# Attention in a fused block: the text exponentials read PSUM, one instruction per head with the row maximum as bias

## The chip, the cores and the metric

One Trainium2 chip, one core of it. The number is the device time of one execution in microseconds (us); the median of three runs of the kernel before is 1979.81 us.

## The reference

Images are cut to patches and projected, text rows are put behind them, and the 164 rows of each of the 32 batches go through causal attention with 16 heads of 16, a layer norm before it, and then through a mixture of experts.

```python
h = _L0_tok_ref(x, L0_tok_W)                 # 32 x 36 patch rows
h = jnp.concatenate([h, txt], axis=1)        # 32 x (36 + 128) rows of 256
# attention on layernorm(h):
scores = jnp.einsum('bhqd,bhkd->bhqk', q, k) / jnp.sqrt(jnp.float32(HEAD_DIM))
scores = jnp.where(mask, scores, jnp.float32(NEG))
attn = jax.nn.softmax(scores, axis=-1)
out = jnp.einsum('bhqk,bhkd->bhqd', attn, v)
h = h + out @ Wo.T + bo
h = h + _L0_ffn_ref(_layernorm(h), ...)      # 2 shared and 8 routed experts, top 2
```

## The kernel before

Four stages follow each other: `patch_embed`, `attention`, `router`, `experts`. The change touches `attention` only.

Attention runs in 64 steps, two for each batch `b`: an even and an odd one, each with 8 of the 16 heads (`HG = 8`). Each engine has its own program, written out in order; semaphores tie them together, and no engine takes its instructions in another order than the one in its program. Eight steps are unrolled ahead of a loop of four steps a pass, and a tail of three steps ends the work. Three generations are in flight: in step `s` TensorE makes the scores of `s`, the exponentials are those of `s-1`, and the probabilities of `a = s-2` are transposed and multiplied with the values.

Names: `sc` (`at_scores` in the profile) holds the text-to-text scores of 8 heads, 128 x 1024 numbers in PSUM; `sc_p` (`at_scores_p`) those against the patches. `top` is the row maximum of each head. `e_tt` and `e_p` are the shifted scores and then the exponentials in SBUF, with two buffers each. `turn` (`at_turn`) is the PSUM in which the exponentials are transposed; `eT_tt`, `eT_tp`, `eT_pp` are the transposed ones in a high and a low half of 16 bits: ScalarE writes the high half (`turned_high`, L562) and VectorE, from the same PSUM, the low half (`turned_low`, L671). `back` holds the factor that undoes the scaling of the scores.

In one step the engines do this, in this order (odd steps have the work on the values, even steps the output projection and the next batch's `xn`):

- VectorE: `shift` of step `s-1` (L706 the text scores minus `top`, L707 the patch scores minus `top`), `turned_low` of `eT_tt` twice, values or `oT` low, `qk_low`, the maximum over the patches (L694), `turned_low` of `eT_tp` and `eT_pp`, the maximum over the text (L699, L702), the residual (even steps), `divide` (L715, L719), `x_low` (even steps).
- ScalarE: `turned_high` of `eT_tt` twice, `oT` or values high, `qk_high` (L575), the exponential of `e_tt` in place (L565), `turned_high` of `eT_tp` and `eT_pp`, the exponential of `e_p`, `x_high` (even steps).
- TensorE: transposes of `e_tt` (L454), `turn_o` or the values, queries and keys, patch scores (which wait for `shifted`), transposes of `e_p` (`turn_patches`, L459 and L463, which wait for the second `turned_low`), text scores, output projection (even steps), probabilities times values (wait for the fourth `turned_low`), transposes of the next `xn` (even steps).
- GpSimd: `blocks` (L620), the keys spread to one block per head for the next step, and the normalised rows of a later batch.

Since TensorE's text scores of step `s` stand behind patch scores that wait for `shifted` of `s-1`, `sc` is read out before it is written again.

Of the kernel before, what the change touches and what calls it, by code (L numbers as in the profile page):

```python
# [8 lines left out]
ACT = mybir.ActivationFunctionType  # L9
ALU = mybir.AluOpType  # L10
AX = mybir.AxisListType.X

P = 128
BATCH, CHANNELS, IMAGE, PATCH = 32, 3, 96, 16
GRID = IMAGE // PATCH
NPATCH = GRID * GRID
FLAT = CHANNELS * PATCH * PATCH
TEXT = 128
# [3 lines left out]
HEADS, HD = 16, 16  # L22
HG = P // HD
# [9 lines left out]
def reached(value, n):  # L33

    return not isinstance(value, int) or value >= n
# [153 lines left out]
def attention(nc, A, T, w1s, w2s):  # L189
# [11 lines left out]
    with ExitStack() as ctx:  # L201
# [12 lines left out]
        power, inv_power = sb("attn_power", [P, 4]), sb("attn_inv_power", [P, 4])  # L214
        w_scale, b_scale, back = sb("attn_w_scale", [P, 4]), sb("attn_b_scale", [P, 3]), sb("attn_back", [P, 2])
# [15 lines left out]
        e_tt = [sb(f"e_tt{i}", [P, HG, TEXT]) for i in range(2)]  # L231
        e_p = [sb(f"e_p{i}", [P, 2, HG, HALF]) for i in range(2)]

        top = sb("top", [P, 2, HG])
        eT_tt = sb("eT_tt", [P, 2, HG, P], F16)
# [24 lines left out]
                 "s_done maxed shifted exp_done t_done t_hi t_lo o_done inverted o_ready ot_done ot_hi ot_lo wo_done "  # L260
# [4 lines left out]
        with nc.Block() as block:  # L265
# [48 lines left out]
            def _(dve):  # L314
                n_link = [0]

                def link(ins):
                    ins.then_inc(S["chain"], 1)
                    n_link[0] += 1
                    dve.wait_ge(S["chain"], n_link[0])  # L320
# [20 lines left out]
                dve.scalar_tensor_tensor(back[:, 0:1], power[:, 0:1], HD ** -0.5 / QKV_SCALE ** 2, power[:, 1:2], ALU.mult, ALU.mult)  # L341
                link(dve.scalar_tensor_tensor(back[:, 1:2], power[:, 2:3], 1 / (QKV_SCALE * WO_SCALE), power[:, 3:4], ALU.mult, ALU.mult))
# [52 lines left out]
        def exponents(q):  # L395
            return (e_tt[q][:].rearrange("p h k -> p (h k)"), e_p[q][:].rearrange("p r h k -> p (r h) k")[:, :, 0:NPATCH])
# [18 lines left out]
        with nc.Block() as block:  # L415
            @block.tensor
            def _(pe):
# [87 lines left out]
                def text_scores(q):  # L505
                    for heads in QUADS:
                        pe.matmul(sc[:, heads, :], identb[:], causal[:], start=True, stop=False)
                        product(sc[:, heads, :], lambda a: qk[q][:, 0, a, TXT], lambda c: kbd[q][:, c, heads, TXT], False).then_inc(S["s_done"], 1)

                def step(s, b, u, i, live=True):  # L510
# [22 lines left out]
                    if live:  # L533
                        text_scores(q)
# [23 lines left out]
            def _(act):  # L558
# [5 lines left out]
                def exponential(t):  # L564
                    return act.activation(t, t, ACT.Exp, scale=back[0:t.shape[0], 0:1])  # L565
# [12 lines left out]
                def step(s, b, u, i, live=True):  # L578
                    g, a = u % 2, s - 2
                    lagged = reached(s, 2) and not (isinstance(s, int) and s >= STEPS + 2)  # L580
                    if lagged:
                        turned_high(a, 0)
                        turned_high(a, 1)
# [12 lines left out]
                    exp = reached(s, 1) and (live or u == 0)  # L596
                    if exp:
                        act.wait_ge(S["shifted"], s)
                        exponential(exponents((u + 1) % 2)[0])
# [3 lines left out]
                    if exp:  # L603
                        for t in exponents((u + 1) % 2)[1:]:
                            last = exponential(t)
                        last.then_inc(S["exp_done"], 1)
# [59 lines left out]
            def _(dve):  # L666
# [37 lines left out]
                def shift(s, q):  # L704
                    dve.wait_ge(S["maxed"], 2 * s + 2)
                    dve.tensor_tensor(e_tt[q][:], sc[:], top[:, 0].unsqueeze(2).to_broadcast([P, HG, TEXT]), ALU.subtract)  # L706
                    dve.tensor_tensor(e_p[q][:, :, :, 0:NPATCH], by_patches, top[:].unsqueeze(3).to_broadcast([P, 2, HG, NPATCH]),  # L707
                                      ALU.subtract).then_inc(S["shifted"], 1)
# [1067 lines left out]
```

## Time and profile before

| | |
|---|---|
| median of three runs | 1979.81 us (1979.26 to 1980.16) |
| the profiled execution | 1976.28 us, of it span of the trace 1974.5 us |
| patch embedding and preparation | 0 to about 147 us |
| attention | about 147 to 770 us |
| router | about 770 to 905 us |
| experts | about 905 us to the end |

The page gives each engine's busy time in the whole span and in 40 slices. From 200 to 700 us every slice is alike, since the loop repeats the same pair of steps. The rest is read there: busy time per stretch, the list of who waits for whom, and the instructions in order of time over one pair of steps.

### The profile page before, as it was taken

The page shows a single profiled execution, that of the slowest core. Times are in us where ns is not written, and L with a number is a line of the kernel's source. Part 1 is how long each engine was busy: PE and PEld are TensorE (multiplying, and loading weights), DVE is VectorE, ACT ScalarE, POOL GpSimd, SP SyncE. Part 2 cuts the span into 40 slices and gives each one's busy share as a digit, 9 for nine tenths or more (in the row PEclk, how much of TensorE's full clock was granted, in tenths as well). Part 3 has the DMA queues.
Part 4 walks back from the last instruction along what each step waited for, and adds up shares of the span by engine and source line. Part 5 has one row for each costly group of instructions (what it writes and reads, how often), then busy time and mean ns, then how long its engine had stood idle before and what let it go on. Part 6 is the DMA issues. An engine that isn't in the chain of part 4 may idle for free.

```text
span 1974.5 us, 47443 instructions
## 1 busy us (share of the span) xinstructions
PE 1675.7 (85%) x16147; PEld 1399.3 (71%) x16211; DVE 1356.0 (69%) x2702; ACT 828.5 (42%) x1647; POOL 717.2 (36%) x656
## 2 busy tenths in 40 slices
PE   0729999999999994376999159999999999999987
PEld 0616767767676772365888148888989999999876
DVE  0459889898988985786777057765555555565676
ACT  1005555555555552433443046554444444343422
POOL 0077676776767672542434500000000000000376
PEclk9859999999999996557999679999999999999998
DMA  7630100100010013244665234331111111111365
GB/s 189 199 118 5 44 26 23 43 23 26 23 43 26 23 43 105 92 145 152 210 207 181 88 104 135 123 107 48 48 48 48 48 48 48 48 48 48 111 190 178
DMA packets 124140, 170.86 MB, mean 87 GB/s; under 512 B 11948, under 2 KB 108540, under 8 KB 123868
## 3 DMA queue, kind: packets, MB, share of 16 engines
q1 hardware_dynamic: 114252, 143.34, 22.4%
q0 software_dynamic: 9840, 26.88, 4.3%
q8 instruction: 29, 0.48, 0.1%
q14 instruction: 19, 0.16, 0.0%
HBM read 102.81 MB, written 67.37 MB: 86 GB/s over the span
## 4 chain that ended last, share of the span: by engine, by line
PE 36%; issue 9%; POOL 7%; DMA 1%; DVE 1%; POOLq 0%; ACT 0%; DVEq 0%; ACTq 0%
PE f_ps L1442 6%; PE f_ps L1443 6%; PE f_ps L1444 6%; PE f_y L1456 6%; PE f_y L1455 6%; PE f_y L1454 6%; POOL slot_rows L1688 4%; POOL f_arena L1710 2%; PE f_t L1430 1%; POOL f_sent L1682 1%; DMA f_arena<-y_rows,slot 1%; DMA out_dram<-f_arena 0%; DVE f_arena L1610 0%; DVE w1r L1242 0%; DMA f_sent<-xn_rows 0%
## 5 line engine op out<-in xcount | busy, mean ns | idle before, releaser
L1710 POOL DMA_INDIRECT f_arena<-y_rows,slot x82 | 86.7, 1057 | 731.1 <-DMA y_rows<-f_out 703.3
L620 POOL TENSOR_TENSOR kbd<-qk,head_of 128x1312 f16<-128x1312 f16 x130 | 305.5, 2370 | 121.5 <-DVE qk L670 121.5
L1523 ACT ACTIVATE f_hf<-f_ps,b1T_r,scale_r 128x256 f32<-128x256 f32 x384 | 196.0, 561 | 303.5 <-PE f_ps L1444 303.5
L1523 ACT ACTIVATE f_hf<-f_ps,b1T_s,scale_s 128x256 f32<-128x256 f32 x336 | 171.4, 561 | 242.3 <-PE f_ps L1444 202.3
L1442 PE MATMUL f_ps<-f_xh,w1s 128*128 128x256 f16 x672 | 185.1, 275 | 65.5 <-DVE f_xl L1562 65.5
L1442 PE MATMUL f_ps<-f_xh,w1r 128*128 128x256 f16 x768 | 209.3, 273 | 1.2 <-issue 1.2
L1444 PE MATMUL f_ps<-f_xh,w1r 128*128 128x256 f16 x768 | 209.3, 273 | 0.0
L1454 PE MATMUL f_y<-w2r,f_hh 128*128 x768 | 209.3, 273 | 0.0
L1443 PE MATMUL f_ps<-f_xl,w1r 128*128 128x256 f16 x768 | 209.3, 273 | 0.0
L1455 PE MATMUL f_y<-w2r,f_hh 128*128 x768 | 209.3, 273 | 0.0
L1456 PE MATMUL f_y<-w2r,f_hl 128*128 x768 | 209.3, 273 | 0.0
L1454 PE MATMUL f_y<-w2s,f_hh 128*128 128x256 f16 x672 | 185.8, 276 | 11.1 <-DVE f_sent L1591 5.7
L1455 PE MATMUL f_y<-w2s,f_hh 128*128 128x256 f16 x672 | 185.8, 276 | 0.0
L1456 PE MATMUL f_y<-w2s,f_hl 128*128 128x256 f16 x672 | 185.8, 276 | 0.0
L1443 PE MATMUL f_ps<-f_xl,w1s 128*128 128x256 f16 x672 | 185.1, 275 | 0.0
L1444 PE MATMUL f_ps<-f_xh,w1s 128*128 128x256 f16 x672 | 184.9, 275 | 0.0
L1584 DVE SCALAR_TENSOR_TENSOR f_out<-f_y,scale_r,f_arena 128x256 f32<-128x256 f32 x96 | 42.0, 479 | 171.4 <-PE f_y L1456 167.7
L1571 DVE SCALAR_TENSOR_TENSOR f_hl<-f_hf,scale_r,f_hh 128x512 f16<-128x512 f32 x192 | 144.3, 751 | 6.9
L1571 DVE SCALAR_TENSOR_TENSOR f_hl<-f_hf,scale_s,f_hh 128x512 f16<-128x512 f32 x168 | 126.4, 752 | 6.0
L1569 DVE TENSOR_SCALAR f_hh<-f_hf,scale_r 128x512 f16<-128x512 f32 x192 | 93.4, 486 | 43.2 <-ACT f_hf L1523 39.8
L1442 PEld LDWEIGHTS f_ps<-f_xh,w1s 128*128 128x128 f16 x672 | 66.4, 99 | 74.6 <-issue 64.0
L1569 DVE TENSOR_SCALAR f_hh<-f_hf,scale_s 128x512 f16<-128x512 f32 x168 | 82.8, 493 | 51.4 <-ACT f_hf L1523 49.6
(299 smaller groups left out, 3995.8 us busy)
## 6 DMA issues: line engine op xcount, KB each, us to landing
f_arena<-in_L_ffn_W_r_dram SPq DMA_DIRECT2D x64, 512.0 KB, 4.7
slot_rows<-attn_zeros SPq DMA_DIRECT2D x16, 784.0 KB, 3.3
f_rows<-slot_rows SPq DMA_DIRECT2D x48, 256.0 KB, 2.6
y_rows<-f_out SPq DMA_DIRECT2D x48, 256.0 KB
f_rows<-xn_rows SPq DMA_DIRECT2D x21, 256.0 KB, 5.0
xn_rows<-r_xn SPq DMA_DIRECT2D x41, 128.0 KB, 1.7
base_rows<-r_h SPq DMA_DIRECT2D x41, 128.0 KB, 1.7
f_sent<-xn_rows POOLq DMA_DIRECT2D x41, 128.0 KB, 2.4
```

The source lines that it names most:

```text
L620: last = g.tensor_tensor(kbd[q][:, part], qk[q][:, 1, part].unsqueeze(1).to_broadcast([P, HG, SEQ]), head_of[:].unsqueeze(2).to_broadcast( ...
L1442: pe.matmul(o, w1_at(HI, k, col), xh[:, k, :], start=k == 0, stop=False)
L1443: pe.matmul(o, w1_at(HI, k, col), xl[:, k, :], start=False, stop=False)
L1444: mm = pe.matmul(o, w1_at(LO, k, col), xh[:, k, :], start=False, stop=k == KD - 1)
L1454: pe.matmul(o, hh[q][:, j, col], w2_at(HI, j), start=first and j == 0 and b == 0, stop=False)
L1455: pe.matmul(o, hh[q][:, j, col], w2_at(LO, j), start=False, stop=False)
L1456: mm = pe.matmul(o, hl[q][:, j, col], w2_at(HI, j), start=False, stop=last and j == HJ - 1 and b == BLK - 1)
L1523: last = act.activation(hf[p % 2][:, j2, :], pair[p][:, j2, :], ACT.Gelu, bias=bias_of(2 * p + j2), scale=scale[:, 1:2])
L1569: dve.tensor_scalar(hh[q][:, o, :], hf[p % 2][:], scale[:, 2:3], None, ALU.mult).then_inc(S["staged"], 1)
L1571: dve.scalar_tensor_tensor(hl[q][:, o, :], hf[p % 2][:], scale[:, 2:3], hh[q][:, o, :], ALU.mult, ALU.subtract).then_inc(S["h_ready"], 1)
L1688: g.indirect_dma_start(T["xg"][:, :], bass.IndirectOffsetOnAxis(ap=T["slot"][:, which, t:t + 1], axis=0), sent[:, q], None, bounds_check=N ...
L1710: g.indirect_dma_start(y[q][:, b], None, T["y"][:, :], bass.IndirectOffsetOnAxis(ap=T["slot"][:, which, t:t + 1], axis=0), bounds_check=NT ...
```

## The change

A new small tile `less` (128 x 8, two buffers) takes `top` times the negative of the factor in `back`. VectorE writes it in `shift`, in place of the subtraction over 128 x 1024 text scores. ScalarE then makes the exponentials of the text scores straight from PSUM, one instruction of 128 x 128 for each of the 8 heads, with `less` as bias and `back` as scale, and writes `e_tt`. These eight stand first in ScalarE's step, ahead of `turned_high`; before, the one exponential of `e_tt` stood behind `qk_high`. TensorE's text scores now wait for the last of the eight (`text_exp`). The exponential of the patches stays one instruction and waits for `shifted` itself.

```diff
--- before.py
+++ after.py
@@ -212,6 +212,7 @@
         w = sb("attn_w", [P, 4, 2, KD, D], F16)
         big, big_all = sb("attn_big", [P, 7]), sb("attn_big_all", [P, 7])
         power, inv_power = sb("attn_power", [P, 4]), sb("attn_inv_power", [P, 4])
+        minus_back = sb("attn_minus_back", [P, 1])
         w_scale, b_scale, back = sb("attn_w_scale", [P, 4]), sb("attn_b_scale", [P, 3]), sb("attn_back", [P, 2])
         head_of = sb("head_of", [P, HG], F16)
         one = sb("attn_one", [P, 2 * KD], F16)
@@ -232,6 +233,7 @@
         e_p = [sb(f"e_p{i}", [P, 2, HG, HALF]) for i in range(2)]
 
         top = sb("top", [P, 2, HG])
+        less = [sb(f"less{i}", [P, HG]) for i in range(2)]
         eT_tt = sb("eT_tt", [P, 2, HG, P], F16)
         eT_tp = sb("eT_tp", [P, 2, PAIRS, P], F16)
         eT_pp = sb("eT_pp", [P, 2, PAIRS, NPATCH], F16)
@@ -257,7 +259,7 @@
         zeros = sb("attn_zeros", [P, ZROWS * D // P])
         names = ("rows_in gap_zeroed centred zeroed rest_zeroed shared_in w_turned w_high w_low bn_done eps_done consts_done "
                  "bigs reduced chain xn_ready xt_done x_hi x_lo x_doubled qk_done qk_hi qk_lo kbd_ready v_done v_hi v_lo "
-                 "s_done maxed shifted exp_done t_done t_hi t_lo o_done inverted o_ready ot_done ot_hi ot_lo wo_done "
+                 "s_done maxed less_ready shifted text_exp exp_done t_done t_hi t_lo o_done inverted o_ready ot_done ot_hi ot_lo wo_done "
                  "hb_ready h2_ready").split()
         S = {n: sem(n) for n in names}
         h2_stored = [sem(f"h2_stored{i}") for i in range(2)]
@@ -339,6 +341,7 @@
                 dve.tensor_scalar(b_scale[:], inv_power[:, 0:3], QKV_SCALE, None, ALU.mult)
 
                 dve.scalar_tensor_tensor(back[:, 0:1], power[:, 0:1], HD ** -0.5 / QKV_SCALE ** 2, power[:, 1:2], ALU.mult, ALU.mult)
+                dve.scalar_tensor_tensor(minus_back[:], power[:, 0:1], -(HD ** -0.5) / QKV_SCALE ** 2, power[:, 1:2], ALU.mult, ALU.mult)
                 link(dve.scalar_tensor_tensor(back[:, 1:2], power[:, 2:3], 1 / (QKV_SCALE * WO_SCALE), power[:, 3:4], ALU.mult, ALU.mult))
                 link(dve.tensor_tensor(b_in[:], b_in[:], b_scale[:].unsqueeze(2).to_broadcast([P, 3, KD]), ALU.mult))
                 dve.wait_ge(S["rows_in"], 16)
@@ -392,8 +395,8 @@
             for u in range(3):
                 tail(STEPS + u, BATCH + u // 2, u)
 
-        def exponents(q):
-            return (e_tt[q][:].rearrange("p h k -> p (h k)"), e_p[q][:].rearrange("p r h k -> p (r h) k")[:, :, 0:NPATCH])
+        def patch_exponents(q):
+            return e_p[q][:].rearrange("p r h k -> p (r h) k")[:, :, 0:NPATCH]
 
         def turned(part, n):
 
@@ -502,7 +505,9 @@
                     pe.matmul(out[1], identb[:], causal_p[:].rearrange("p h k -> p (h k)"), start=True, stop=False)
                     product(out[1], lambda a: qk[q][:, 0, a, 0:P], lambda c: kbd[q][:, c, :, PAT], False).then_inc(S["s_done"], 1)
 
-                def text_scores(q):
+                def text_scores(s, q):
+                    if reached(s, 1):
+                        pe.wait_ge(S["text_exp"], s)
                     for heads in QUADS:
                         pe.matmul(sc[:, heads, :], identb[:], causal[:], start=True, stop=False)
                         product(sc[:, heads, :], lambda a: qk[q][:, 0, a, TXT], lambda c: kbd[q][:, c, heads, TXT], False).then_inc(S["s_done"], 1)
@@ -531,7 +536,7 @@
                         pe.wait_ge(S["t_lo"], ROUNDS * a + 2)
                         turn_patches(q)
                     if live:
-                        text_scores(q)
+                        text_scores(s, q)
 
                     if lagged:
                         pe.wait_ge(S["t_lo"], ROUNDS * a + 4)
@@ -561,8 +566,11 @@
                     to, src = turned(HI, n)
                     act.activation(to, src, ACT.Copy, scale=E_SCALE).then_inc(S["t_hi"], 1)
 
-                def exponential(t):
-                    return act.activation(t, t, ACT.Exp, scale=back[0:t.shape[0], 0:1])
+                def exponentials(s, q):
+                    act.wait_ge(S["less_ready"], s + 1)
+                    for h in range(HG):
+                        last = act.activation(e_tt[q][:, h, :], sc[:, h, :], ACT.Exp, bias=less[q][:, h:h + 1], scale=back[:, 0:1])
+                    last.then_inc(S["text_exp"], 1)
 
                 def x_high(b, par):
                     act.wait_ge(S["xt_done"], b + 1)
@@ -578,6 +586,9 @@
                 def step(s, b, u, i, live=True):
                     g, a = u % 2, s - 2
                     lagged = reached(s, 2) and not (isinstance(s, int) and s >= STEPS + 2)
+                    exp = reached(s, 1) and (live or u == 0)
+                    if exp:
+                        exponentials(s - 1, (u + 1) % 2)
                     if lagged:
                         turned_high(a, 0)
                         turned_high(a, 1)
@@ -593,17 +604,13 @@
                         last.then_inc(S["v_hi"], 1)
                     if live:
                         qk_high(s + 1, (u + 1) % 2)
-                    exp = reached(s, 1) and (live or u == 0)
-                    if exp:
-                        act.wait_ge(S["shifted"], s)
-                        exponential(exponents((u + 1) % 2)[0])
                     if lagged:
                         turned_high(a, 2)
                         turned_high(a, 3)
                     if exp:
-                        for t in exponents((u + 1) % 2)[1:]:
-                            last = exponential(t)
-                        last.then_inc(S["exp_done"], 1)
+                        act.wait_ge(S["shifted"], s)
+                        t = patch_exponents((u + 1) % 2)
+                        act.activation(t, t, ACT.Exp, scale=back[:, 0:1]).then_inc(S["exp_done"], 1)
                     if g == 0 and live:
                         x_high(b + 1, (u // 2 + 1) % 2)
 
@@ -703,7 +710,7 @@
 
                 def shift(s, q):
                     dve.wait_ge(S["maxed"], 2 * s + 2)
-                    dve.tensor_tensor(e_tt[q][:], sc[:], top[:, 0].unsqueeze(2).to_broadcast([P, HG, TEXT]), ALU.subtract)
+                    dve.tensor_scalar(less[q][:], top[:, 0], minus_back[:], None, ALU.mult).then_inc(S["less_ready"], 1)
                     dve.tensor_tensor(e_p[q][:, :, :, 0:NPATCH], by_patches, top[:].unsqueeze(3).to_broadcast([P, 2, HG, NPATCH]),
                                       ALU.subtract).then_inc(S["shifted"], 1)
 
```

On ScalarE, one odd step in the steady order, from the high halves of the transposed text exponentials to the exponential of the patches. Before:

```order
L562 ACTIVATE eT_tt<-at_turn 128x512 [waits t_done] x2
L592 ACTIVATE v_t<-at_v 128x16x16 [waits v_done]
L592 ACTIVATE v_p<-at_v 64x8x16 x2
L575 ACTIVATE qk<-at_x,attn_b 128x164 [waits qk_done]
L575 ACTIVATE qk<-at_x,attn_b 128x164
L565 ACTIVATE e_tt<-e_tt,attn_back 128x1024 [waits shifted]
L562 ACTIVATE eT_tp<-at_turn 128x512 [waits t_done]
L562 ACTIVATE eT_pp<-at_turn 128x144 [waits t_done]
L565 ACTIVATE e_p<-e_p,attn_back 128x16x36
```

The same step of the changed kernel:

```order
L572 ACTIVATE e_tt<-at_scores,less,attn_back 128x128 [waits less_ready]
L572 ACTIVATE e_tt<-at_scores,less,attn_back 128x128 x7
L567 ACTIVATE eT_tt<-at_turn 128x512 [waits t_done] x2
L603 ACTIVATE v_t<-at_v 128x16x16 [waits v_done]
L603 ACTIVATE v_p<-at_v 64x8x16 x2
L583 ACTIVATE qk<-at_x,attn_b 128x164 [waits qk_done]
L583 ACTIVATE qk<-at_x,attn_b 128x164
L567 ACTIVATE eT_tp<-at_turn 128x512 [waits t_done]
L567 ACTIVATE eT_pp<-at_turn 128x144 [waits t_done]
L613 ACTIVATE e_p<-e_p,attn_back 128x16x36 [waits shifted]
```

The text exponentials moved from behind `qk` to the head of the step, ahead of both `eT_tt`, and are eight.

On VectorE, the turn of a step, from the last normalised output to the low halves of the transposed text exponentials. Before:

```order
L719 TENSOR_TENSOR attn_o_p<-at_v,inv_p 36x128
L671 SCALAR_TENSOR_TENSOR xT<-at_x,xT 128x2x164 [waits x_hi]
L706 TENSOR_TENSOR e_tt<-at_scores,top 128x1024 [waits maxed]
L707 TENSOR_TENSOR e_p<-at_scores_p,top 128x16x36
L671 SCALAR_TENSOR_TENSOR eT_tt<-at_turn,eT_tt 128x512 [waits t_hi] x2
```

And in the changed kernel:

```order
L726 TENSOR_TENSOR attn_o_p<-at_v,inv_p 36x128
L678 SCALAR_TENSOR_TENSOR xT<-at_x,xT 128x2x164 [waits x_hi]
L713 TENSOR_SCALAR less<-top,attn_minus_back 128x8 [waits maxed]
L714 TENSOR_TENSOR e_p<-at_scores_p,top 128x16x36
L678 SCALAR_TENSOR_TENSOR eT_tt<-at_turn,eT_tt 128x512 [waits t_hi] x2
```

The subtraction of 128 x 1024 is gone and `less` stands in its place; all else is in the same order.

## Rows read from the trace of the kernel before

**Rows 1.** Busy time by stretch: microseconds, busy time of each engine, TensorE's granted clock.

```profile
core 0: us, PE busy (x) PEld busy (x) DVE busy (x) ACT busy (x) POOL busy (x), PEclk, DMA share, GB/s
200.00:700.00 500.00, 483.21 (x5529) 352.07 (x5582) 450.01 (x1042) 270.56 (x575) 357.49 (x287) 1.00 0.08 31
```

**Rows 2.** Who waited for whom, 200 to 700 us: total, times, longest.

```profile
POOL kbd L620 <- DVE qk L670: 100.6, 26, 3.9
DVE inv L715 <- PE at_v L421: 21.6, 52, 0.6
PEld at_turn L459 <- DVE eT_tt L671: 18.4, 52, 0.4
PEld at_v L421 <- DVE eT_pp L671: 17.1, 26, 0.7
```

**Rows 3.** VectorE in order of time, one pair of steps: start, length, instruction, [idle].

```profile
507.46 1.22 DVE L706 TENSOR_TENSOR e_tt<-at_scores,top 128x1024 f32<-128x1024 f32 x1
508.59 0.75 DVE L707 TENSOR_TENSOR e_p<-at_scores_p,top 128x576 f32<-128x576 f32 x1
509.26 1.28 DVE L671 SCALAR_TENSOR_TENSOR eT_tt<-at_turn,eT_tt 128x512 f16<-128x512 f32 x2
...
515.21 0.21 DVE L715 RECIPROCAL inv<-at_v 128x8 f32<-128x8 f32 x1 [0.26 <-PE at_v L421]
...
516.07 1.22 DVE L706 TENSOR_TENSOR e_tt<-at_scores,top 128x1024 f32<-128x1024 f32 x1
...
526.74 1.22 DVE L706 TENSOR_TENSOR e_tt<-at_scores,top 128x1024 f32<-128x1024 f32 x1
```

**Rows 4.** TensorE in order of time, the odd step of that pair.

```profile
510.59 0.66 PE L459 MATMUL at_turn<-ident,e_p 128*128 128x128 f32 x4
...
511.77 0.81 PE L421 MATMUL at_scores<-kbd,qk 128*128 128x512 f16 x3 [0.16 <-issue]
...
513.61 0.77 PE L421 MATMUL at_v<-v_t,eT_tt 128*128 128x17 f16 x24 [0.17 <-DVE eT_pp L671]
...
515.02 1.07 PE L454 MATMUL at_turn<-ident,e_tt 128*128 128x128 f32 x8
```

**Rows 5.** ScalarE in order of time, the same step.

```profile
507.15 1.08 ACT L562 ACTIVATE eT_tt<-at_turn 128x512 f16<-128x512 f32 x2
...
510.34 1.15 ACT L565 ACTIVATE e_tt<-e_tt,attn_back 128x1024 f32<-128x1024 f32 x1
```

**Rows 6.** Instruction groups: line, engine, shapes, count | busy us, mean ns | idle.

```profile
L620 POOL TENSOR_TENSOR kbd<-qk,head_of 128x1312 f16<-128x1312 f16 x130 | 305.5, 2370 | 121.5 <-DVE qk L670 121.5
L1523 ACT ACTIVATE f_hf<-f_ps,b1T_s,scale_s 128x256 f32<-128x256 f32 x336 | 171.4, 561 | 242.3 <-PE f_ps L1444 202.3 <-DVE f_hl L1571 40.1
L562 ACT ACTIVATE eT_tt<-at_turn 128x512 f16<-128x512 f32 x128 | 69.5, 594 | 100.7 <-PE at_turn L454 96.3
L562 ACT ACTIVATE eT_pp<-at_turn 128x144 f16<-128x144 f32 x64 | 18.6, 291 | 0.0
L592 ACT ACTIVATE v_t<-at_v 128x256 f16<-128x256 f32 x32 | 12.4, 387 | 21.5 <-PE at_v L421 21.5
L702 DVE TENSOR_TENSOR top<-top,at_scores_p 128x8 f32<-128x8 f32 x64 | 10.4, 162 | 2.2
```

**Rows 7.** ScalarE in order of time, two activations of the experts in a row.

```profile
1301.57 1.02 ACT L1523 ACTIVATE f_hf<-f_ps,b1T_s,scale_s 128x256 f32<-128x256 f32 x2 [3.53 <-PE f_ps L1444]
```

**Rows 8.** TensorE in order of time: attention's start, its middle and its tail.

```profile
155.98 0.55 PE L421 MATMUL at_scores_p<-kbd,qk 128*128 128x288 f16 x3 [1.76 <-POOL kbd L620]
...
502.68 1.58 PE L421 MATMUL at_turn<-attn_w,attn_oT 128*128 128x256 f16 x12
...
749.04 0.66 PE L459 MATMUL at_turn<-ident,e_p 128*128 128x128 f32 x4 [2.04 <-DVE eT_tt L671]
...
751.33 2.85 PE L421 MATMUL at_turn<-attn_w,attn_oT 128*128 128x256 f16 x12 [1.26 <-DVE eT_pp L671]
```

**Rows 9.** Busy time by stretch, at the start and in the tail of attention.

```profile
152.00:156.00 4.00, 2.24 (x24) 1.83 (x23) 3.81 (x7) 2.39 (x5) 4.00 (x3) 1.00 0.01 2
751.00:755.00 4.00, 3.67 (x40) 2.34 (x41) 1.05 (x4) 0.17 (x1) 0.00 (x0) 0.50 0.00 0
```

## The prediction

> **What bounds the kernel now.** I read the busy time by stretch first. In the 500 us in the middle of attention TensorE is busy 483 us, VectorE 450, ScalarE 271 and GpSimd 357 [rows 1]. So two engines are nearly full and ScalarE is half idle; by shares alone, moving work from VectorE to ScalarE looks cheap. The list of waits corrects this. TensorE waits for VectorE's low halves `eT_tt` in all 52 steps, 18.4 us in total, and for `eT_pp` in 26 of them; VectorE waits for TensorE's attention output in all 52 [rows 2]. Each wait is short, but they close a ring, and a ring is bound by its length and not by any engine's share.
>
> The instructions in order of time show the ring. VectorE starts `shift` at 507.46, ends the second low half at 509.26 + 1.28 = 510.54 [rows 3], and TensorE's transposes of the patches start at 510.59 [rows 4]. Text scores follow at 511.77, the products with the values at 513.61, ended by 515.02 [rows 4]; VectorE's reciprocal starts at 515.21, having idled for just this, and the next `shift` starts at 516.07 [rows 3]. Nothing on this path has slack. Two steps take 526.74 - 507.46 = 19.28 us [rows 3], the odd one 8.61 and the even one 10.67, which has the output projection and the next rows besides.
>
> **The first part: VectorE's work.** It loses 64 subtractions, each of which holds the engine 508.59 - 507.46 = 1.13 us [rows 3], and gets 64 instructions on 128 x 8 numbers. The nearest row, a maximum over 128 x 8, takes 0.16 us [rows 6]. VectorE is freed of about 0.97 us a step, 62 us in all. Whether that is gained depends on what now ends last ahead of the transposes.
>
> **The second part: what one head costs ScalarE.** No row shows an exponential of 128 x 128 from PSUM with bias and scale both read from a tile. The nearest are the experts' activations, PSUM to fp32 in SBUF with both operands from tiles: 0.561 us for 256 columns [rows 6], and two of them in 1.02 us [rows 7], so the second starts 1.02 - 0.56 = 0.46 us after the first; they overlap by 0.10. The price of a column is in the copies, 0.594 us for 512 and 0.387 for 256 [rows 6]: 0.207 / 256 = 0.81 ns, so 128 columns less save 0.104 us. One exponential is 0.457 us, one starts every 0.356, and eight take 7 x 0.356 + 0.457 = 2.95 us, against 1.15 for the one before [rows 5]. Most of the eight is fixed cost, paid eight times. Bounds: if the two operands cost nothing, the copy of 144 columns, 0.291 us [rows 6], less the overlap of 0.10, gives 7 x 0.19 + 0.29 = 1.6 us; if nothing overlaps, 8 x 0.457 = 3.66. I take 2.95, since its row has the same operands and ports.
>
> The Trainium skill (ScalarE: Activation LUTs, What ACT_TABLE_LOAD costs) puts an ACTIVATE at 186 ns plus 0.833 ns a column plus about 93 ns for each pointer operand, with an overlap of about 93 ns. By that, as an estimate, the eight take 3.18 us, and the sum below would be 0.23 x 63 = 14 us more, 2124. For the experts' 256 columns the page gives 585 ns where the trace has 561, so I keep the trace.
>
> **The third part: where the eight stand.** This decides the sign. Before, ScalarE wrote both high halves `eT_tt` at 507.15 to 508.23 [rows 5], under cover of VectorE's `shift` (507.46 to 509.26 [rows 3]), and its exponential ran at 510.34, on nobody's path. Now the eight stand ahead of those high halves, and cannot start until `less` is there, which VectorE writes in the place of the old subtraction, behind `divide` and `x_low`. So ScalarE idles through the end of the step, makes eight exponentials, then the high halves, and only then VectorE can make the low ones. The stretch from the start of `shift` to the second low half is:
>
> - before: 510.54 - 507.46 = 3.08 us, three instructions of VectorE;
> - after: `less` 0.16, passing it on 0.05 (as 510.54 to 510.59 [rows 3, 4]), eight exponentials 2.95, the first high half 0.59 [rows 6], passing on 0.05, two low halves 1.28 [rows 3]: 5.08 us. The second high half and `e_p` minus `top` lie under these.
>
> That is 2.00 us more a step. It applies in every step that has both a shift and transposed probabilities, 63 of them (steps 2 to 64): 126 us. The rest of the ring, from TensorE's transposes of the patches to the next `shift`, keeps its length: `qk`, `eT_tp` and `eT_pp` on ScalarE and VectorE all move with the start of these transposes. VectorE will then idle about 3 us a step ahead of `eT_tt` and the 0.97 us that it was freed of lies in that gap: worth nothing.
>
> **The edits that cost nothing.** TensorE's new wait for `text_exp` stands behind `turn_patches`, which waits for a low half made after the eight; it is always met. The patches' exponential is alone behind its wait on `shifted`, which is earlier still. `qk_low` comes about 3 us later within its step, and behind it GpSimd's `blocks`, 2 x 2.37 us [rows 6], ahead of which GpSimd idles 3.9 us in each odd step now [rows 2]. It ends some 2 us before the next patch scores if steps are 2 us longer. The instruction `minus_back` runs once. The router and the experts don't change.
>
> **The clock.** It is granted in full throughout attention [rows 1]. In the changed kernel TensorE idles once a step for what it idles now plus 2.0 us, about 2.2 to 2.4 us, ahead of the patches' transposes. Two places bound what that does. In the start, an idle of 1.76 us left the clock at 1.00 (2.4 GHz) [rows 8, 9]. In the tail, idles of 2.04 and 1.26 us with little between them were followed by 0.50 (1.2 GHz) [rows 8, 9], and the 12 matmuls of the output projection took 2.85 us for 1.58 [rows 8]. In a step of 11 us a second gap of a microsecond is missing, so I expect the clock to hold mostly and to fall now and then: three falls at 1.3 us, 4 us.
>
> **The sum.** The profiled execution is 1976.28 us; 1976.28 + 126 + 4 = 2106. The median of the runs is 3.5 us above the profiled one, so 2110 us, of which the attention's 19.28 us a pair become 23.3.
>
> **The rivals.**
>
> (a) The ring as above, 2098 to 2122.
>
> (b) The clock falls often. Each spell costs the text scores about 1.3 us, or with the output projection 2.6 [rows 8]; in a quarter to a half of the 63 steps that is 20 to 40 us on top of 2106: 2126 to 2150. For it speaks that the new idle is longer than the 2.04 us that stood ahead of a fall; against it, that dense work lies on both sides.
>
> (c) The eight run closer than I think. At the lower bound of 1.6 us the stretch is 3.73 us, 0.65 more than before, 41 us: 2021. Halfway, 2063. Against it: a bias and a scale from tiles are in the row I used.
>
> (d) Nothing overlaps: 3.66 us, 0.71 x 63 = 45 us more: 2150.
>
> (e) Faster. If VectorE's load rather than the ring sets the pace, taking 0.97 us off it in each step shows, until TensorE is full. What it waits for VectorE's low halves, (18.4 + 17.1) / 26 = 1.4 us a pair [rows 2], is the most that can go: 32 x 1.4 = 44 us, 1936. The price decides it: it needs the eight and the high halves behind them done within the 3.08 us that the stretch takes now, so the eight in 3.08 - 0.16 - 0.59 - 1.28 - 0.10 = 0.95 us, below my lower bound. Only if the chip overlapped ScalarE's short instructions nearly wholly would it come.
>
> (f) No change: the eight at exactly the price that the subtraction gave back, again about 1 us.
>
> **Chances.** (a) 0.50, (b) 0.18, (c) 0.14, (d) 0.08, (e) 0.06, (f) 0.04. The predicted time is (a)'s, 2110 us. The range 2070 to 2150 holds (a), (b), (d) and the upper part of (c), some 0.8. A difference under 0.2% (4 us) can't be told from none in this kernel; faster by more 0.06, within it 0.04, slower by more 0.90.
>
> **What would show it.** In the changed kernel: pairs of steps 23.3 us long, against 19.28; `e_tt` as 512 instructions of about 0.46 us, one each 0.36; ScalarE idle ahead of the first, released by `less`; VectorE idle for about 3 us a step ahead of `eT_tt`, released by ScalarE; TensorE idle about 2.2 us ahead of `turn_patches`, released by `eT_tt`'s low half; all stages after attention as long as now. The forecast is wrong if the eight end within a microsecond, if TensorE's idle stays under half a microsecond, or if the granted clock in attention falls well below 1.00.

## The result and the profile after

The changed kernel takes 2165.47 us in the median, 186 us more than before (1979.53); the ratio is 1.0927, with a 95% interval of 1.0896 to 1.0958. I had put 2110 us with a range of 2070 to 2150. Three executions took 2158, 2163 and 2168 us with a granted clock of 0.90 over their spans; a fourth, of 2248 us with 0.81, counts in the median but not in the ratio, and the runs below are held against 2163, the median of the three. The profiled one took 2158.07 us, so it stands 182 us above the profiled one of before.

The page of the changed kernel, its span, the busy times and the granted clock in 40 slices:

```profile
span 2156.3 us, 47906 instructions
...
PE 1712.9 (79%) x16147; PEld 1417.7 (66%) x16211; DVE 1315.0 (61%) x2703; ACT 933.9 (43%) x2095; POOL 717.5 (33%) x656
...
PEclk9869989899999999855599985999999999999998
```

VectorE is busy 41 us less than before, ScalarE 105 more, and the span is 182 longer. TensorE, with the same matmuls, is busy 37 us more: some of them ran at the lower clock. The busy times by stretch, to be held against [rows 1]; the second row is one fall of the clock:

```profile
200.00:700.00 500.00, 397.88 (x4312) 284.72 (x4350) 325.28 (x812) 274.18 (x725) 281.13 (x225) 0.93 0.06 23
519.00:522.00 3.00, 2.67 (x9) 1.13 (x9) 2.72 (x6) 1.22 (x3) 2.38 (x2) 0.50 0.00 0
```

In the same 500 us there are 4312 matmuls for 5529. VectorE's share fell as well, from 450 to 325 us: no engine is near full. The waits from 200 to 700 us answer to [rows 2]:

```profile
POOL kbd L627 <- DVE qk L677: 172.5, 41, 5.8
DVE eT_tt L678 <- ACT eT_tt L567: 112.0, 40, 2.8
ACT e_tt L572 <- DVE less L713: 109.8, 41, 5.3
PEld at_turn L462 <- DVE eT_tt L678: 103.7, 40, 3.2
```

The two new ones are the ring's. ScalarE waits for `less` in all 41 steps, and VectorE for ScalarE's high half in 40, 2.8 us each. TensorE's wait for `eT_tt` was 0.35 us a step and is 2.6, which includes its weight loads (PEld); the matmuls themselves stand idle 1.9 us there in odd steps and 2.1 to 2.9 us in even ones.

The ring, in the order of time, VectorE first; to be held against [rows 3]:

```profile
513.02 0.22 DVE L713 TENSOR_SCALAR less<-top,attn_minus_back 128x8 f32<-128x8 f32 x1
513.15 0.75 DVE L714 TENSOR_TENSOR e_p<-at_scores_p,top 128x576 f32<-128x576 f32 x1
516.70 1.29 DVE L678 SCALAR_TENSOR_TENSOR eT_tt<-at_turn,eT_tt 128x512 f16<-128x512 f32 x2 [2.80 <-ACT eT_tt L567]
...
524.80 0.69 DVE L713 TENSOR_SCALAR less<-top,attn_minus_back 128x8 f32<-128x8 f32 x1
...
548.18 0.97 DVE L713 TENSOR_SCALAR less<-top,attn_minus_back 128x8 f32<-128x8 f32 x1
```

ScalarE in between [rows 5]:

```profile
513.28 2.90 ACT L572 ACTIVATE e_tt<-at_scores,less,attn_back 128x128 f32<-128x128 f32 x8 [0.71 <-DVE less L713]
516.04 1.12 ACT L567 ACTIVATE eT_tt<-at_turn 128x512 f16<-128x512 f32 x2
```

And TensorE [rows 4]:

```profile
518.05 0.66 PE L462 MATMUL at_turn<-ident,e_p 128*128 128x128 f32 x4 [1.90 <-DVE eT_tt L678]
...
519.57 1.49 PE L424 MATMUL at_scores<-kbd,qk 128*128 128x512 f16 x3 [0.33 <-issue]
```

The stretch from the start of the shift to the second low half is 516.70 + 1.29 - 513.02 = 4.97 us where it was 3.08. The eight exponentials take 2.90 us. That is the mechanism as worked out, at 1.89 us for 2.00 in this odd step. Two things come on top. Three text-score matmuls take 1.49 us for 0.81 [rows 4], since the clock is at 0.50 there (1.2 GHz). The trace has 22 such falls between 200 and 920 us, most of them within 1 us after an idle of 1.9 us. And `less` takes 0.22 us here, but 0.69 and 0.97 elsewhere.

What `less` waits for is seen on GpSimd in order of time:

```profile
544.41 4.71 POOL L627 TENSOR_TENSOR kbd<-qk,head_of 128x1312 f16<-128x1312 f16 x2 [5.77 <-DVE qk L677]
549.08 0.62 POOL L635 TENSOR_TENSOR xn<-h_text,ln_mean 128x256 f32 x1
```

The long `less` started at 548.18 and ended at 549.15; GpSimd's spreading of the keys ended at 549.12. The short one at 513.02 fell in a pause of GpSimd. `less` is always short at the start of an odd step (513.02); the long ones all stand at the start of an even step, where 22 of the 32 take 0.69 us or more.

### The profile page after: what moved, and what is told of

It is laid out like the page before. It is cut to its first block, busy times and chain, and to the rows that moved or that the text cites. A ratio compares the mean times of both kernels' runs of the same rounds, so it can differ in the third digit from the quotient of the medians.

```text
span 2156.3 us, 47906 instructions
## 1 busy us (share of the span) xinstructions
PE 1712.9 (79%) x16147; PEld 1417.7 (66%) x16211; DVE 1315.0 (61%) x2703; ACT 933.9 (43%) x2095; POOL 717.5 (33%) x656
## 4 chain that ended last, share of the span: by engine, by line
PE 33%; issue 8%; POOL 6%; DMA 2%; DVE 1%; POOLq 0%; ACT 0%; DVEq 0%; ACTq 0%
PE f_ps L1449 5%; PE f_ps L1450 5%; PE f_ps L1451 5%; PE f_y L1462 5%; PE f_y L1463 5%; PE f_y L1461 5%; POOL slot_rows L1695 4%; POOL f_arena L1717 1%; PE f_t L1437 1%; POOL f_sent L1689 1%; DMA f_arena<-y_rows,slot 1%; DMA out_dram<-f_arena 1%; DVE f_arena L1617 0%; DVE w1r L1249 0%; DMA slot_rows<-f_sent,slot 0%
## 5 line engine op out<-in xcount | busy, mean ns | idle before, releaser
L572 ACT ACTIVATE e_tt<-at_scores,less,attn_back 128x128 f32<-128x128 f32 x512 | 185.8, 468 | 167.0 <-DVE less L713 167.0
L678 DVE SCALAR_TENSOR_TENSOR eT_tt<-at_turn,eT_tt 128x512 f16<-128x512 f32 x128 | 82.4, 686 | 176.7 <-ACT eT_tt L567 176.7
L462 PE MATMUL at_turn<-ident,e_p 128*128 128x128 f32 x256 | 47.0, 312 | 145.4 <-DVE eT_tt L678 145.4
L424 PE MATMUL at_scores<-kbd,qk 128*128 128x512 f16 x384 | 133.6, 467 | 14.1 <-issue 14.1
```

What stands on the lines that cost most here:

```text
L424: mm = pe.matmul(out, left(a), right(c), start=first and n == 0, stop=last and n == 2)
L572: last = act.activation(e_tt[q][:, h, :], sc[:, h, :], ACT.Exp, bias=less[q][:, h:h + 1], scale=back[:, 0:1])
```

## The experiments

**Filler matmuls in the gap (e1).** Does the clock's fall cost anything, in a kernel whose TensorE waits anyway?

```diff
                     out = [sc_p[:, n, 0:HG * NPATCH] for n in range(2)]
+                    for _ in range(4):
+                        product(out[0], lambda a: qk[q][:, 0, a, TXT], lambda c: kbd[q][:, c, :, PAT])
                     product(out[0], lambda a: qk[q][:, 0, a, TXT], lambda c: kbd[q][:, c, :, PAT])
```

> The changed kernel, with the patch scores' first product (3 matmuls of 288 columns) issued four times more ahead of its normal place, each overwriting the last with the same numbers. This puts about 1.4 us of work into TensorE's idle ahead of the patches' transposes and moves nobody else's work. Theory (ring and clock): TensorE's idle falls to about 0.7 us a step, the granted clock stays at 1.00 from 200 to 800 us, the pairs of steps take 22.9 to 23.6 us, and the time is 2100 to 2125 us. Rival (the clock's falls cost nothing since TensorE has slack, the whole excess is the ring): the time stays at 2155 to 2170 us even though the clock is full.

Measured: 2125.5 us, ratio 1.0746 (1.0717 to 1.0774). More matmuls, and 38 us less time. By stretch, and the same wait as above:

```profile
200.00:700.00 500.00, 459.02 (x5053) 334.86 (x5052) 341.51 (x848) 286.77 (x761) 292.74 (x236) 1.00 0.07 25
```

```profile
DVE eT_tt L680 <- ACT eT_tt L569: 117.3, 42, 2.8
...
PEld at_turn L462 <- DVE eT_tt L680: 50.4, 42, 1.7
```

VectorE's wait for ScalarE is 2.8 us as before the edit: the ring is untouched, and only the clock is whole. So the falls cost some 38 us here; e12 and e5 below give 29. The upper end of the expectation, 2125, is what came, with most pairs of steps at 23.6 us.

**less as a product of two tensors (e2), and with the filler (e3).** The end of both lines, which signals `less_ready`, is left out here.

```diff
-dve.tensor_scalar(less[q][:], top[:, 0], minus_back[:], None, ALU.mult)
+dve.tensor_tensor(less[q][:], top[:, 0], minus_back[:].to_broadcast([P, HG]), ALU.mult)
```

> The changed kernel with the small multiplication that makes less written as a product of two tensors (minus_back broadcast) instead of a tensor by a per-partition scalar. In the changed kernel's trace less takes 0.22 us, or up to 0.97 where GpSimd is in the middle of an instruction, and then ends with it. Theory (this form waits for GpSimd's instruction to end, a two-tensor form does not): less is 0.2 us in all 64 steps, the pairs lose 0.45 us on average, 14 us: about 2150, give or take 10 since the clock's falls may sit elsewhere. Rival (VectorE is held up by something else at that time, such as the semaphore or its queue): less keeps its long cases and the time stays at 2165.

> Both edits: filler matmuls and less as a product of two tensors. Only the longer ring is left. Theory: pairs of 22.9 us throughout against 19.2, that is 3.7 x 32 = 118 us over before, about 2098 (2090 to 2105), and a spread between the executions of under 3 us. Rival (the excess over the 126 us of the ring is not these two): 2130 or more.

Measured: 2171.8 us (ratio 1.0974, 1.0945 to 1.1004) and 2122.9 us (1.0727, 1.0688 to 1.0766). My theory fell, and with it the 2150 and 2098 us that it gave: the two-tensor form waits just as the other did. The instructions on `less` in e3, shortest, median and longest in ns:

```profile
L715 DVE TENSOR_TENSOR less<-top,attn_minus_back x64: 155/267/967, 148.0 to 884.4; 128x8 f32<-128x8 f32 x64
```

**less with its input in PSUM, with the filler (e5).** What both forms share is that all their inputs lie in SBUF. Here VectorE writes the maximum also into eight free columns of the patch scores' bank, and `less` reads it there.

```diff
+                    dve.tensor_tensor(top_m, top[:, 0], top_t, ALU.max)          # top_m: sc_p, 8 free columns
                     dve.tensor_tensor(top[:, 0], top[:, 0], top_t, ALU.max).then_inc(S["maxed"], 1)
...
-dve.tensor_scalar(less[q][:], top[:, 0], minus_back[:], None, ALU.mult)
+dve.tensor_scalar(less[q][:], top_m, minus_back[:], None, ALU.mult)
```

> The kernel with the filler matmuls, and less read from PSUM: VectorE writes the final maximum a second time, into eight free columns of the patch scores' bank (0.16 us a step, ahead of divide where it idles), and less is made from there by a per-partition scalar, so it has one input and that one not in SBUF. Theory (the long cases of less are a wait for GpSimd to leave the second SBUF port, which an instruction with two SBUF inputs or a fast one-input form needs): less takes 0.2 to 0.25 us in all steps, pairs fall from 23.6 to 22.9 us, about 22 us in all: 2100 to 2106. Rival (less waits for GpSimd for another reason, or its long cases lie under other work): less stays at 0.8 to 0.97 in half of the steps, or the time stays at 2122 to 2128.

Measured: 2109.1 us, ratio 1.0656 (1.0632 to 1.0680).

```profile
L717 DVE TENSOR_SCALAR less<-at_scores_p,attn_minus_back x64: 205/217/227, 149.4 to 867.6; 128x8 f32<-128x8 f32 x64
```

All 64 are short now, although one instruction more is in the step, and 16 us are gone against e1; I had expected about 22, so 2109.1 lies just outside 2100 to 2106. That GpSimd merely works at another time is ruled out: in 31 of the 32 even steps GpSimd still spreads the keys for 0.5 to 0.7 us after `less` has ended, as here, where it ends at 547.51:

```profile
542.81 4.70 POOL L630 TENSOR_TENSOR kbd<-qk,head_of 128x1312 f16<-128x1312 f16 x2 [5.75 <-DVE qk L680]
...
546.73 0.23 DVE L717 TENSOR_SCALAR less<-at_scores_p,attn_minus_back 128x8 f32<-128x8 f32 x1
```

Pairs of steps are 22.9 us long. With clock and `less` out of the way, the rest over before is 129 us: the ring.

**Half of the eight (e4).** The kernel leaves out four of the eight heads' exponentials; in their place `e_tt` is filled with ones once, by a line not shown.

```diff
-                    for h in range(HG):
+                    for h in range(HG // 2):
```

> The changed kernel, in the same places, with the exponentials of only four of the eight heads; the other four keep ones, so half of the text exponentials are left out. Theory (the length of ScalarE's burst ahead of the high halves sets the ring): the burst falls from 2.9 to about 1.5 us, the stretch from less to the second low half from 5.0 to 3.55 us, TensorE's idle to about 0.9 us so the clock holds, and pairs take 20.0 to 20.8 us: 2005 to 2030 us. Rival (the order and the wait on less cost, whatever the burst's length): above 2100.

Measured: 2044.7 us, ratio 1.0325 (1.0296 to 1.0354), 15 us above what I expected. Its pairs of steps are 20.8 us at full clock: `less` is long in nearly every second step here. Five falls of the clock are left from 200 to 800 us (0.99), each 1.6 us behind an idle of 1.5 us. With 1.4 us less burst the time is some 120 us shorter than the changed kernel's, ring, `less` and clock together. Against e1, where `less` is long as well and the clock is whole, it is 81 us, and a pair is 2.8 us shorter (20.8 for 23.6): twice the 1.4 us, so the burst's length stands on the ring in full.

**The eight behind qk, where the one stood (e6), and with the filler (e9).**

```diff
-                    if exp:
-                        exponentials(s - 1, (u + 1) % 2)
                     if lagged:
                         turned_high(a, 0)
...
                         qk_high(s + 1, (u + 1) % 2)
+                    if exp:
+                        exponentials(s - 1, (u + 1) % 2)
```

> The changed kernel with the eight exponentials moved back to where the one stood before, behind qk_high. Theory (the place ahead of the high halves costs, since the high halves are what TensorE's patch transposes wait for): TensorE no longer waits for eT_tt, but for text_exp ahead of the text scores, about 1.7 us a step; pairs of about 21.6 us, 2050 to 2075 us, so roughly half of the ring's excess is the place and half the eight's length wherever they stand. Rival (the length of the burst alone counts): 2120 and more. Rival (the place alone counts, half idle ScalarE hides the eight): 1975 to 1990.

Measured: 2129.9 us, ratio 1.0755 (1.0731 to 1.0778), far above all but the rival of the burst's length. The waits from 200 to 700 us and the stretch:

```profile
PEld at_scores L512 <- ACT e_tt L572: 82.5, 41, 2.0
...
DVE eT_tp L678 <- ACT eT_tp L567: 72.7, 42, 1.9
```

```profile
200.00:700.00 500.00, 420.97 (x4492) 299.20 (x4490) 337.97 (x840) 286.96 (x753) 287.03 (x231) 0.91 0.07 25
```

TensorE's wait moved to where it was expected, 1.9 us ahead of the text scores, but I had again taken the clock as nearly full. It is 0.91, so this run alone can't tell a longer ring from falls of the clock; e9 does.

> The eight behind qk_high (as e6) together with the filler matmuls of e1 among the patch scores, which here only move TensorE's idle later. e6 came out at 2130 us where I had put 2050 to 2075, with the clock at half in 290 us of attention. Theory (the ring of e6 is as worked out, 21.6 to 21.9 us a pair, and the rest is the clock): with the clock full the time is 2055 to 2070 us. Rival (the ring of e6 is longer than worked out): the clock is full and the time stays over 2100.

Measured: 2069.7 us, ratio 1.0465 (1.0440 to 1.0490).

```profile
200.00:700.00 500.00, 470.15 (x5347) 364.64 (x5391) 364.56 (x906) 313.24 (x822) 310.34 (x247) 1.00 0.07 27
```

So e6 is a ring of 90 us and 60 us of clock. Against e5, the place ahead of the high halves is worth some 40 of the ring's 129 us; the other 90 stay when the eight stand where the one stood, because then TensorE's text scores and `eT_tp` wait for them. (A part of e9's 90 is `less`, 0.65 us long in one step of four, so the place is worth somewhat more than 40.)

**less made earlier (e7).** `less` as in e5, but right behind the maximum, ahead of the residual and `divide`; no filler.

```diff
                     dve.tensor_tensor(top[:, 0], top[:, 0], top_t, ALU.max).then_inc(S["maxed"], 1)
+                    dve.wait_ge(S["maxed"], 2 * s + 2)
+                    dve.tensor_scalar(less[q][:], top_m, minus_back[:], None, ALU.mult).then_inc(S["less_ready"], 1)
```

> The changed kernel with less made at the end of the maximum over the text, ahead of the residual and divide, and read from PSUM; the exponentials still stand at the head of ScalarE's step, behind x_high in even steps. Theory (the eight wait for less, and ScalarE idles 0.7 to 5.3 us ahead of them): the burst starts about 1 us earlier before even steps, and before odd steps only as early as x_high lets it, about 0.7 us; pairs 21.4 us, 2040 to 2060 us. Rival (less is not what starts the burst): 2150 and more.

Measured: 2049.5 us, ratio 1.0353 (1.0332 to 1.0374), as expected: 114 us less than the changed kernel. Three things changed at once: `less` is made earlier, it reads PSUM, and the maximum is written twice. e12 below has the last two alone and takes 2138.4 us, so the earlier place is worth 89 us, with the clock's share in it. Its pairs take 21.2 us. TensorE still idles 1.1 to 1.3 us in each step for `eT_tt`, and the granted clock is 1.00 from 200 to 700 us.

**The eight spread over ScalarE's idle places (e8), with the wait of the text scores split (e11).** On top of e7, with the heads as an argument of `exponentials`:

```diff
                     def step(s, b, u, i, live=True):       # ScalarE
-                    if exp:
-                        exponentials(s - 1, (u + 1) % 2)
+                    if exp and g == 0:
+                        exponentials(s - 1, (u + 1) % 2, (0, 1, 2, 3))
...
                         qk_high(s + 1, (u + 1) % 2)
+                    if exp and g == 0:
+                        exponentials(s - 1, (u + 1) % 2, (4, 5, 6, 7))
...
                     if g == 0 and live:
+                        exponentials(s, u % 2, range(HG))
                         x_high(b + 1, (u // 2 + 1) % 2)
```

> A version meant to keep VectorE's relief: less as in e7, and the eight placed where ScalarE is idle: in even steps all eight of the own step at its end, ahead of x_high; of the odd steps' scores four at the head of the next step and four behind qk_high. Theory (with the burst out of the path, VectorE's freed 1.0 us a step shows until TensorE is full): pairs 18.4 to 18.9 us against 19.2, clock full, 1955 to 1972 us. Rival (the burst of 2.9 us can't be hidden in a step of 9.6 us, since each place delays something that TensorE waits for): 1985 to 2020.

Measured: 1975.5 us, ratio 0.9981 (0.9967 to 0.9995). Pairs are 18.80 us against 19.2, but the time fell by 4 us only. A part of what the steady pairs save is lost at attention's start, where the first pair takes 17.8 us for 15.0; the last output projection starts at 764.5 us, 4.6 us earlier than before. Then the wait split in two, with a signal of ScalarE behind each four:

```diff
-                    if reached(s, 1):
-                        pe.wait_ge(S["text_exp"], s)
-                    for heads in QUADS:
+                    for n, heads in enumerate(QUADS):
+                        if reached(s, 1):
+                            pe.wait_ge(S["text_exp"], 2 * s - 1 + n)
```

> e8 with the wait of TensorE's text scores split: the first four heads' scores wait for the first four exponentials only, the others for the last four. In e8 TensorE idles 0.7 us in each pair ahead of the text scores. Theory (that wait is on the ring): pairs fall from 18.80 to 18.2 to 18.6 us, 6 to 18 us less than e8: 1958 to 1970. Rival (another chain of equal length stands behind it): same as e8 within 3 us.

Measured: 1970.1 us, ratio 0.9949 (0.9933 to 0.9965): faster than both kernels, by 9.5 us or 0.5% than before and by 193 than the changed one (183 by e10). Pairs are 18.63 us; this and the time lie just outside what I expected (18.2 to 18.6 us, 1958 to 1970 us). Its stretch of 500 us:

```profile
200.00:700.00 500.00, 483.10 (x5709) 364.16 (x5762) 421.20 (x1129) 361.53 (x965) 367.04 (x294) 1.00 0.08 32
```

VectorE is down from 450 to 421 us with 3% more steps done [rows 1], and ScalarE carries the exponentials at 361. So VectorE's relief has some worth when the burst is off the path, though far from the 44 us of rival (e).

**less from PSUM without the filler (e12).** In the changed kernel a long `less` also makes TensorE's idle longer. Is the clock's cost only a second effect of it?

> The changed kernel with less read from PSUM as in e5, but without the filler. In the changed kernel TensorE idles 1.9 us ahead of the patches' transposes in odd steps, and 2.1 us in even steps with a short less or up to 2.9 with a long one. Theory (idles of 1.9 to 2.1 us suffice for a fall of the clock now and then): less is short in all steps, the ring and the time fall by its 16 us, and the clock still falls, so 2130 to 2150 us. Rival (only the idles of 2.7 us and more, which the long less makes, bring the falls; the clock's 38 us are a second effect of less): the clock stays at 1.00 and the time is 2105 to 2115, as in e5.

Measured: 2138.4 us, ratio 1.0807 (1.0787 to 1.0827). The stretch, and one of the idles at which the clock fell:

```profile
200.00:700.00 500.00, 405.95 (x4410) 291.44 (x4448) 326.02 (x872) 279.50 (x739) 286.57 (x231) 0.93 0.06 24
```

```profile
415.12 1.00 PE L463 MATMUL at_turn<-ident,e_p 128*128 128x128 f32 x4 [1.89 <-DVE eT_tt L679]
```

The clock is 0.93 as before, with idles of 1.9 to 2.3 us and none longer; the four transposes take 1.00 us for 0.66 [rows 4]. The rival is out: against e5, which is the same kernel with the filler, the clock costs 29 us by itself. Within attention the two comparisons with and without filler agree better than the medians do. The output projection's matmuls, with their first and last start in us, in the kernel before, the changed one, e1, e12 and e5:

```profile
L421 PE MATMUL at_turn<-attn_w,attn_oT x384: 272/273/421, 177.0 to 769.1; 128*128 128x256 f16 x96, 128*36 128x256 f16 x96
L424 PE MATMUL at_turn<-attn_w,attn_oT x384: 272/273/421, 188.3 to 946.1; 128*128 128x256 f16 x96, 128*36 128x256 f16 x96
L424 PE MATMUL at_turn<-attn_w,attn_oT x384: 272/273/421, 186.4 to 912.3; 128*128 128x256 f16 x96, 128*36 128x256 f16 x96
L425 PE MATMUL at_turn<-attn_w,attn_oT x384: 272/273/421, 187.0 to 927.7; 128*128 128x256 f16 x96, 128*36 128x256 f16 x96
L425 PE MATMUL at_turn<-attn_w,attn_oT x384: 272/273/422, 187.7 to 893.9; 128*128 128x256 f16 x96, 128*36 128x256 f16 x96
```

The filler makes attention end earlier by 946.1 - 912.3 = 33.8 us and by 927.7 - 893.9 = 33.8 us. What is left to 38 and to 29 lies in the stages behind attention, which no edit touches and which differ by some us from one execution to the next.

**The changed kernel again (e10).**

> The changed kernel itself once more, to see how far its executions spread. Theory (where in the steps the clock falls differs from one execution to the next, and a fall costs about 1.3 us or more): medians of 2158 to 2175 us, single executions apart by 10 us or more, while those of e3 and e5 with a full clock lie within 12 us. Rival (its time is as steady as that of the kernel before): within 5 us.

Measured: 2153.4 us, ratio 1.0854 (1.0819 to 1.0889), single executions from 2141 to 2173 us. Those of e3, e5 and e9, at full clock, lie within 12, 5 and 8 us. In the first profiled execution four pairs of steps repeat in 99.0 us, here two in 51.2: the falls lie elsewhere. The median lies below the 2158 to 2175 us that I expected, and the falls alone don't explain the spread, since e2 and e12 have them too and lie within 4 us each; what does stays open. The sum is therefore known only to some 10 us where the clock has a part.

## Why the prediction was wrong, step by step

- **What bounds the kernel: right.** A ring of short waits, with no slack on it. e7 and e4 shorten one link of it and the time follows.
- **The eight, 2.95 us: measured 2.90** for the burst; one was 0.468 us on average for 0.457. The row of the experts' activations was the right one, and the estimate of 3.18 us by the Trainium skill (ScalarE: Activation LUTs) was high by 0.28.
- **The ring, 126 us: measured 129** in e5, the one kernel where nothing else is in the way. The stretch grew by 1.89 us for 2.00, which is 119 us over 63 steps; in the profiled executions attention's last projection starts 893.9 - 769.1 = 125 us later, and the remaining few us lie at attention's start and end and in the stages behind it. The place costs some 40 of it and the length the rest (e5 against e9).
- **VectorE's relief worth nothing: right in this kernel.** It idles 2.8 us a step in that gap, behind the short subtraction of the patches.
- **The clock, 4 us for three falls: this is the step that failed most.** Measured 38 us (2163 to 2125 in e1), 28 by the changed kernel's second measurement (2153), and 29 by e12 and e5. Within attention it is 34 us in both comparisons. I had said that a single idle of 2.2 to 2.4 us with dense work on both sides would hold the clock mostly. The idle's length was about right (1.9 to 2.9 us), what it does was not: there were 22 falls for three, at some 1.5 us each for my 1.3. Idles of 1.9 to 2.3 us, one a step, were enough for a fall every few steps, many of them right behind one of 1.9 us (e12, and 518.05 above). As rival (b) I had this at 20 to 40 us, at a chance of 0.18; the size of the rival was right and its chance too low. The rows of before had both cases, 1.76 us without a fall and 2.04 with one, and the new idle was nearer to the second.
- **less, 0.16 us: missed.** It is 0.22, and 0.69 to 0.97 in most even steps; 16 us at full clock (e1 against e5). I took its price from the maximum over the same 128 x 8 [rows 6], one of whose inputs lies in PSUM, which is just what spares it the wait for GpSimd. The edits that I called free were free: from 200 to 700 us TensorE never waits for `text_exp` or for GpSimd's keys. This one I had priced by the wrong row.
- **The sum.** 129 + 16 + 38 = 183 us, against 183.5 from before to the median of the three executions compared, 2163. I had 126 + 0 + 4. The three terms are successive differences (before to e5, e5 to e1, e1 to the changed kernel), so that they add up proves nothing; what speaks for them is that e12 and e5 give the clock again, and the stretch and the pairs give the ring.
- **The rivals.** (b) is what happened, with `less` on top, which put the time above its 2126 to 2150 us as well (by its own sum, 2106 + 40, the upper end is 2146). (c), (d), (e) and (f) are out: the burst is 2.90 us, neither 1.6 nor 3.66. (e)'s condition, the stretch within 3.08 us, was met in none of the kernels that have all eight at the head of the step; e11 shows a gain only after the eight were spread, 9.5 us for the 44 that were the most that could go.

The Trainium skill states the wait of `less` as a rule (SBUF — State Buffer, Who interferes with whom): VectorE and GpSimd share a pair of SBUF ports as an exclusive lock, which VectorE takes in its two-port modes, which `tensor_scalar` can enter; an instruction with two inputs in SBUF contends as well while GpSimd reads there. The runs agree in all three forms: the scalar form up to 0.97 us, the two-tensor form up to 0.967 (e3), the form that reads PSUM never over 0.227 (e5).

## What to carry to other kernels

When work goes from a full engine to a half idle one, count what stands behind it on the new engine: here eight short instructions at 0.35 us each were put ahead of the high halves that the slowest ring waited for, and an input that came late in the ring held them all. Price a small instruction by a row with its inputs in the same memories, and ask what its neighbour is doing at that time. And where a new idle of TensorE is near one that was followed by a fall of the clock, give the fall a full place in the sum; matmuls that only repeat work in the gap tell it apart at once.

## What the runs showed of the hardware

- Adding TensorE work saved time: twelve redundant matmuls a step, 38 us less (e1), 60 us less (e6 to e9). Ahead of the patches' transposes, idles of up to 1.4 us (e1) and of 1.1 to 1.3 us (e7) left the granted clock at 1.00; one of 1.5 us in every second step brought five falls in 600 us (0.99, e4); idles of 1.9 us and more brought falls (0.93, e12), and 1.9 us ahead of the text scores more of them (0.91, e6).
- A fall costs what it adds to the matmuls under it, since they are on the ring. In e12, from the patches' transposes to the products with the values, with a fall and without:

```profile
302.77 1.11 PE L463 MATMUL at_turn<-ident,e_p 128*128 128x128 f32 x4 [2.10 <-DVE eT_tt L679]
...
310.08 0.77 PE L425 MATMUL at_v<-v_t,eT_tt 128*128 128x17 f16 x24
...
354.29 0.66 PE L463 MATMUL at_turn<-ident,e_p 128*128 128x128 f32 x4 [2.10 <-DVE eT_tt L679]
...
358.49 0.77 PE L425 MATMUL at_v<-v_t,eT_tt 128*128 128x17 f16 x24
```

  That is 7.31 us for 4.20, 3.1 more, and the step with the fall is 15.6 us long for 12.5, also 3.1 more.
- Activations of 128 x 128 from PSUM with bias and scale from tiles start one each 0.35 us, of which 0.10 is for the elements: heads of 128 columns are a costly unit for ScalarE.
